# Products of zeros on TensorE during an attention layer's first waits and between its maxima

### What is the reference?

```python
q = (x @ wq + bq).reshape(B, S, NUM_HEADS, HEAD_DIM)
k = (x @ wk + bk).reshape(B, S, NUM_HEADS, HEAD_DIM)
...
q = _apply_rope(q, cos, sin)
k = _apply_rope(k, cos, sin)
...
scores = jnp.einsum('bhqd,bhkd->bhqk', q, k) / jnp.sqrt(jnp.float32(HEAD_DIM))
causal = jnp.where(jnp.tril(jnp.ones((S, S), jnp.float32)) == 0, -1000000000.0, 0.0)
scores = scores + causal
attn = jax.nn.softmax(scores, axis=-1)
out = jnp.einsum('bhqk,bhkd->bhqd', attn, v)
...
x = _layernorm(x + attention(x))
x = _layernorm(x + experts(x))
```

### What was edited?

GpSimd clears a 128x128 tile `blank` at the start. TensorE multiplies it with itself, 512 columns at a time, into PSUM that later work overwrites: 13 such products ahead of everything else; 18 after the first product into `ps_pv` has been read (TensorE now waits there for `bo_ready`); two in each of the first twelve steps (batches 0 and 1), ahead of the wait for a bank; and, from batch 2 on, one in each of a batch's steps 0 and 1, in the first bank that the step is about to fill. That is 55 and 28 products.

```diff
@@ -67,6 +67,13 @@
 FIRST_BY_ACT = (1, 3, 5, 7, 9, 11)
 
 
+WARM_FIRST = 13
+WARM_MAXIMA = 18
+
+WARM_STEPS = (2,) * 12
+WARM_LATER = (1, 1, 0, 0, 0, 0)
+
+
 W_PARTS = 4
 W_SPLIT = 2
 W_LOAD = (0, 5)
@@ -188,6 +195,7 @@
         ident_bf = sb("ident_bf", [P, P], BF16)
         neg_half = sb("neg_half", [P, 4])
         exp_spare = sb("exp_spare", [P, 1])
+        blank = sb("blank", [P, P], BF16)
         rank = sb("rank", [P, EXPERTS])
 
 
@@ -291,6 +299,7 @@
         w_split = sem("w_split")
         wqkv_ready = sem("wqkv_ready")
         neg_half_set = sem("neg_half_set")
+        blank_set = sem("blank_set")
         spread_cleared = [sem("spread_cleared0"), sem("spread_cleared1")]
         v_zeroed = sem("v_zeroed")
         v_cleared = sem("v_cleared")
@@ -495,6 +504,12 @@
                 pe.matmul(dst, w_low, rows_high, start=False, stop=False)
                 return pe.matmul(dst, w_high, rows_low, start=False, stop=stop)
 
+            def warm(count):
+
+                for _ in range(count):
+                    pe.matmul(ps_pv[:, 0, :], blank[:], blank[:].unsqueeze(1).to_broadcast([P, 4, P]),
+                              start=True, stop=True)
+
             def project(p, k):
                 i = p % 2
                 bank, full = fill("project", p, k)
@@ -528,12 +543,20 @@
                         pe.wait_ge(setup_act, 1)
                         pe.wait_ge(setup_dve, 1)
                         pe.matmul(ps_pv[:, 0, 0:D], bv_all, wo_sb[:], start=True, stop=True).then_inc(bo_full, 1)
+                        pe.wait_ge(bo_ready, 1)
+                        warm(WARM_MAXIMA)
                     if m in (0, 2) and n % 2 == 0:
                         pe.wait_ge(spread_set[n // 2 % 2][m // 2], 6 * 16 * (n // 4 + 1))
+                    if s < len(WARM_STEPS):
+                        warm(WARM_STEPS[s])
                     for half in range(2):
                         bank, before = max_bank(s, half)
                         if before:
                             pe.wait_ge(max_read[bank], before)
+                        if s >= len(WARM_STEPS) and half == 0:
+                            for _ in range(WARM_LATER[m]):
+                                pe.matmul(ps_max[:, bank, :], blank[:], blank[:].unsqueeze(1).to_broadcast([P, 4, P]),
+                                          start=True, stop=True)
                         dst = ps_max[:, bank, :].rearrange("p (g q) -> p g q", q=SEQ if wide else P)
                         count = 2 if wide else 4
                         if wide:
@@ -694,6 +717,9 @@
                 for t in range(2 * TILES):
                     last = turn(ps_pv[:, 0, t * P:(t + 1) * P], z2T[:, p % 2, t * P:(t + 1) * P])
                 last.then_inc(emit_full, 1)
+
+            pe.wait_ge(blank_set, 1)
+            warm(WARM_FIRST)
 
             def at_beat(beat):
                 for n, m in due("attend", beat):
@@ -1220,6 +1246,7 @@
                 heads = v_aug[:, i, :, 0:HEADS * SLOT].rearrange("p t (h s) -> p t h s", s=SLOT)
                 pool.memset(heads[:, :, :, 16 + HD], 1.0).then_inc(v_cleared, 1)
 
+            pool.memset(blank[:], 0.0).then_inc(blank_set, 1)
             pool.memset(neg_half[:], -0.5).then_inc(neg_half_set, 1)
             pool.iota(rank[:], pattern=[[-1, EXPERTS]], base=EXPERTS, channel_multiplier=0,
                       allow_small_or_imprecise_dtypes=True)
```

### Where does the old version spend its time?

How to read it: one execution, slowest core, us unless ns; L and a number is a source line. 1 busy time by engine, 2 the same in 40 slices (tenths; PEclk the granted TensorE clock), 3 DMA queues, 4 the chain that set the end, 5 groups by cost and what they waited for, 6 DMA issues and landing times.

```text
span 516.1 us, 9691 instructions
## 1 busy us (share of the span) xinstructions
PE 447.1 (87%) x3524; PEld 304.4 (59%) x3524; DVE 381.7 (74%) x717; ACT 323.3 (63%) x537; POOL 261.9 (51%) x240
## 2 busy tenths in 40 slices
PE   4388988999999998899887898889898989898982
PEld 3245555565556565556554576657676767676761
DVE  5375668858886787885772279988888888888883
ACT  3103447656666663564666587678888888888881
POOL 5233456745656563573453334355555555555653
PEclk9675779989998997897998799999999999999996
DMA  4516122154240404105003402334324233333300
GB/s 129 120 42 199 51 58 70 43 125 124 51 118 10 117 23 97 31 26 125 25 3 88 80 27 64 72 82 108 101 83 100 83 103 83 103 81 102 83 21 20
DMA packets 30207, 39.64 MB, mean 77 GB/s; under 512 B 3792, under 2 KB 14032, under 8 KB 30160
## 3 DMA queue, kind: packets, MB, share of 16 engines
q1 hardware_dynamic: 29680, 38.24, 29.0%
q10 hardware_dynamic: 480, 0.79, 0.7%
HBM read 23.94 MB, written 2.23 MB: 51 GB/s over the span
## 4 chain that ended last, share of the span: by engine, by line
PE 45%; DVE 21%; ACT 12%; issue 10%; POOL 8%; DMA 2%; SPq 0%; POOLq 0%; ACTq 0%; DVEq 0%
PE ps_pv L615 8%; PE ps_max L561 7%; DVE row_max L931 6%; POOL probs L1205 5%; DVE spread L1056 5%; PE ps_max L541 4%; ACT probs L778 3%; PE ps_pass L494 3%; PE ps_score L494 3%; PE ps_max L494 2%; ACT spread L849 2%; PE ps_max L496 2%; PE ps_max L495 2%; PE ps_score L495 2%; PE ps_score L496 2%
## 5 line engine op out<-in xcount | busy, mean ns | idle before, releaser
L931 DVE TENSOR_REDUCE row_max<-ps_max 128x2 f32<-128x512 f32 (+1 forms) x192 | 126.3, 685 | 46.0 <-PE ps_max L561 46.0
L778 ACT ACTIVATE probs<-ps_score 128x1024 f32<-128x1024 f32 x96 | 98.2, 1023 | 90.9 <-PE ps_score L581 90.6
L1056 DVE TENSOR_TENSOR spread<-probs,spread 128x512 fp32r<-128x512 f32 x128 | 111.3, 879 | 25.6 <-ACT spread L849 25.2
L1205 POOL TENSOR_TENSOR probs<-probs 128x512 f32<-128x512 f32 x56 | 87.0, 1554 | 80.3 <-DVE probs L1068 80.2
L1187 POOL TENSOR_SCALAR_AFFINE_SELECT probs<-probs 128x512 f32<-128x512 f32 (+1 forms) x96 | 77.2, 808 | 93.2 <-ACT probs L778 92.9
L842 ACT ACTIVATE probs<-ps_max,b_sb 128x512 f32<-128x512 f32 x128 | 88.1, 688 | 36.0 <-PE ps_max L496 34.5
L849 ACT ACTIVATE spread<-probs 128x512 fp32r<-128x512 f32 x128 | 79.7, 624 | 0.0
L494 PE MATMUL ps_score<-spread,w_high 128*128 128x512 f32 x128 | 54.4, 425 | 17.6 <-DVE spread L1056 16.6
L541 PE MATMUL ps_max<-mask_bf,ident_bf 128*128 128x256 bf16 (+1 forms) x192 | 53.1, 333 | 16.7 <-DVE row_max L931 9.9
L615 PE MATMUL ps_pv<-probs,v_aug 128*32 128x256 f32 (+1 forms) x1024 | 59.5, 370 | 4.3 <-POOL probs L1187 4.3
L561 PE MATMUL ps_max<-spread 31*128 31x128 f32 (+1 forms) x512 | 57.9, 326 | 3.7 <-ACT probs L778 2.9
(11 more groups left out here) (111 smaller groups left out, 679.2 us busy)
## 6 DMA issues: line engine op xcount, KB each, us to landing
early<-score_rows SPq DMA_DIRECT2D x32, 512.0 KB, 4.9
spread<-parts SPq DMA_DIRECT2D x90, 128.0 KB, 2.7
early<-in_xT SPq DMA_DIRECT2D x8, 256.0 KB, 3.0
x_bo<-in_x SPq DMA_DIRECT2D x8, 256.0 KB, 2.8
out<-probs SPq DMA_DIRECT2D x8, 256.0 KB, 5.1
spread<-neg_max SPq DMA_DIRECT2D x64, 4.0 KB
x1T<-in_w SPq DMA_DIRECT2D x1, 1024.0 KB, 5.7
spread<-parts ACTq DMA_DIRECT2D x6, 128.0 KB, 4.2
```

Source lines behind the costliest of these rows:

```text
L778: act.activation(probs[:, n % 2, m * 2 * BANK:(m + 1) * 2 * BANK], ps_score[:].rearrange("p a b -> p (a b)"), ACT.Exp, scale=SCALE).then_i ...
L931: dve.tensor_reduce(out=dst, in_=ps_max[:, bank, :].rearrange("p (g q) -> p g q", q=q), axis=AXIS.X, op=ALU.max).then_inc(max_read[bank], 1)
L1056: dve.tensor_tensor(hid_low[:, u % HIDS, :], hid[:, u % HIDS, :], hid_high[:, u % HIDS, :].bitcast(F32), ALU.subtract).then_inc(hid_split, 1)
L1205: pool.tensor_tensor(z2T[:, p % 2, :], before, y_scaled[:, n % 2, :], ALU.add).then_inc(y_added, 1)
```

### What were the times without the change?

| | |
|---|---|
| time, median of 3 runs (lowest to highest) | 516.38 us (515.79 to 517.38) |
| profiled execution, its own time | 517.81 us |
| profiled execution, span in the trace | 516.1 us |
| mean granted TensorE clock in it | 0.912 |
| TensorE busy | 447.1 us (87%), 3524 instructions |
| VectorE busy | 381.7 us (74%) |
| ScalarE busy | 323.3 us (63%) |
| GpSimd busy | 261.9 us (51%) |

### What happened to the run time?

New time over old: 0.972, so faster.

The changed kernel takes 502.61 us (median of 4 runs, 499.69 to 503.67), against 516.77 us for the kernel before in the runs beside it. The ratio is 0.972, with a 95% interval of 0.967 to 0.976: 14 us faster. The ratios leave out executions more than 1.5% above the fastest of their kernel, and the medians are of all of them.

What follows compares the result with a forecast made beforehand. The bound was taken to pass between TensorE and VectorE, TensorE's rate depending on its clock. Gains of 2, 4.5 and 2 us, in sum 8.5 us, off 516.4 us gave about 508 us, 500 to 515 eight times in ten.

Steps and rivals of the forecast that it cites:

- first term: At the start, 13 zero products in TensorE's idle 7 us bring first projections from 0.43 to 0.23 us: 2 us gained.
- second term: From 24 to 60 us, the 18 and the 24 products save half-clock time, less their cost: net 4.5 us gained.
- third term: From 84 to 276 us, the 28 late products save a third of 9 us, less 1 us: 2 us gained.
- The way to slower: Zeros don't hold the clock up, step products run at 0.43 us on the chain: about 524 us; chance of slower 0.07.

### Why was the prediction right in direction and too small?

The forecast was 508 us, faster, 500 to 515 us; measured were 502.6 us, inside that range, with a gain of 14 us where 8.5 us were forecast. The main cause of the gain is the time that TensorE no longer spends at half clock (1.2 instead of 2.4 GHz). Between the first product of probabilities and values and the end of the last maximum it was 37.6 us before and 10.2 us after, and that stretch became 11.3 us shorter, from 214.35 to 203.03 us. The start gained 6.6 us more, and the tail behind the last maximum lost 2.4 us.

**The start, first and second term (2 and 4.5 us, in sum 6.5 us): right, 6.6 us.** The first product of probabilities and values came at 51.36 instead of 57.92 us, and at 49.67 and 51.79 us in two more kernels with the same 55 products. The first term, the 13 products that raise the clock for the first projections (0.23 instead of 0.43 us each), measured 2.7 us: with them and the 28 late products alone that mark came at 55.22 us. The second term, the 18 and the 24, brought it from there to 49.67 to 51.79 us, 3.4 to 5.6 us. The 18 gave most of it: without the 24 the mark came at 52.23 us. They cost little, as argued: the first maxima began at 21.04 us behind them and at 20.80 us without them. That the second term's size fits is in part luck. It took 0.6 as TensorE's share of the chain, which is the 0.57 of 0 to 80 us; from 24 to 60 us, where it was used, the chain of the kernel before gives 0.77. And the 24 gave only 0.4 to 2.6 us, though they hold the clock up: they take 24 x 0.23 = 5.5 us, and with them the chain runs from 36.1 to 46.4 us through the issuing and moving of the second pair's spread, without TensorE.

**The late products, third term (2 us): the mechanism right, the size far too small.** The prediction gave the 28 products a third of 9 us, less 1 us for their cost, the 9 us being 30 us at half clock between 84 and 276 us at 0.3 us each. Measured as a term, they are worth 6.5 to 7.6 us: with the first 55 alone the kernel took 509.1 us, and the 28 took it to 502.6 us; with the 28 alone it took 509.3 us, where the kernel before took 516.9 us. Both factors were low. In the changed kernel all of the 30 us are gone (its granted clock from 74 us to the last maximum is 1.00), where a third was forecast. And each microsecond was worth 11.3 / 27.4 = 0.41 us, the products' cost included, where the prediction counted 0.3. That is half of 0.6, about TensorE's average share of the chain (0.57); but in the falls themselves TensorE has 0.98 of the chain. The products cost little, as they stand ahead of waits for VectorE's maxima and take time from them: these waits for a bank shrank from 6.7 us in 20 to 1.8 us in 4 in the profiles, and all its idle time in the stretch from 17.6 to 13.8 us.

**That it is the place, not the work, which counts.** With the same 83 products, but the 28 put into steps 2 and 3 of each batch, where TensorE hardly waits, the kernel took 516.4 us, a ratio of 0.997 to the kernel before. The half-clock time in the stretch was 30.7 us, as without them, and the stretch was 6.0 us longer than without them. In the kernel before, each of the six falls begins behind waits in steps 0 and 1, where TensorE waits again and again for 0.15 to 1.42 us; in the kernel with the 28 moved, the granted clock was 0.50 at 126 us, behind two waits of 0.31 us. The Trainium skill, "TensorE: Matmul & The Clock Gate", section "A second HAM failure mode: psum-queue depth-cycling", tells of a kernel whose TensorE idles briefly and often, as it cycles through its PSUM banks, and whose clock swings between two levels. The trace agrees, by the 0.50 behind waits of 0.31 us. The products make falls rarer and don't rule them out. In the five kernels with the 28 in steps 0 and 1 the stretch had 0 to 13.7 us at half clock, in the three without them there 30.7 to 37.6 us. A wait of 1.2 us, which one product of 0.23 us can't fill, stayed in all five, and in three of them the clock fell behind it. The changed kernel's own last fall, from 62 us, came with the products in place and no wait for a bank above 0.16 us; why it came stays open.

**What the sum left out: the tail.** Behind the last maximum no zero products stand, and the last batches wait for exponentials and masks. The clock there was 0.76 before and 0.56 after, and the stretch was 2.4 us longer. With the 28 left out, or with only the 13 or only the 18 beside them, it was 0.75 or 0.76 and 20.7 to 21.0 us, with the other sets 0.56 or 0.57 and 23.4 to 23.6 us. In the first group the clock falls twice, with full clock between, in the second once for some 20 us. Why isn't settled; no run changed the tail by itself.

**The way to slower: didn't come.** It had zeros fail to hold the clock up, and gave 524 us. Zeros count as work for the clock: behind 13 of them the first projections ran 0.23 us apart, and with the 18 and the 28 but without the 13 they ran 0.43 us apart, as before.

### What carries over to other kernels?

Where TensorE's clock falls behind short waits that come back, a product that nothing reads is worth its place where it takes time from those waits; where TensorE doesn't wait it costs its whole time. Read the granted clock by stretch. Price half-clock time with TensorE's share of the chain inside the falls (0.98 here), not with the average of the stretch (0.57): a microsecond was worth some 0.4 us here, where half of that average gives 0.3 and half of 0.98 gives 0.5. Ask what lies on the chain next, as the second pair's DMA did here. Where falls come and go with small shifts, compare marks and stretches, not totals, when parts of a change are told apart, and learn from kernels that are the same up to a mark how far it moves by itself, here 2.1 us.

### What did the runs show of the hardware?

The same 20 zero products ahead of the first maxima took 7.04 us in one kernel and 6.18 us in another with the same instructions up to there, starting within 0.3 us of each other. The 13 products at the start took 4.41 us in the changed kernel and 5.28 us in the one with the 13 and the 28, from the same 1.06 us on:

```profile
1.06 4.41 PE L510 MATMUL ps_pv<-blank 128*128 128x512 bf16 x13 [1.06 <-POOL blank L1249]
```

```profile
1.06 5.28 PE L510 MATMUL ps_pv<-blank 128*128 128x512 bf16 x13 [1.06 <-POOL blank L1249]
```

So the moment at which the clock rises isn't fixed by the work ahead of it. The Trainium skill, "TensorE: Matmul & The Clock Gate", section "Part 1: The HAM clock gate (the "warmup" mystery)", likewise says that the number of slow products at the start varies from run to run of one kernel. The traces agree, by the 4.41 and 5.28 us, in two kernels that are the same up to there.

Executions of one kernel differ in time and clock together: without the 24, one took 496.7 us at a granted clock of 0.960, and another 503.8 us at 0.940; the kernel before took 511.8 us at 0.921 and 517.5 us at 0.912.

Falls of the clock also stood in other places from kernel to kernel: with the first 55 products alone, which all end before 45 us, the clock fell in batch 7, at 125 us, and not in batch 5; in the kernel before it fell in batch 5, at 101 us, and not in batch 7. Whether the change of the start did this, or the execution alone, no run tells.
